# Next sequence's qkv projections and the normaliser matmuls moved into the phase units, with the last product on VectorE

## The chip, the cores and the metric

The kernel runs on one core of one Trainium2 chip. The metric is the device time of one launch in microseconds (us). TensorE is called PE below (PEld is its weight load), VectorE DVE, ScalarE ACT, GpSimd POOL, and SyncE SP.

## What is computed

Four residual layers are applied to x (8 sequences, 1024 positions, 256 channels, float32), each to a layer norm of x:

```python
x = x + _L0_attn_a_ref(_layernorm(x), ...)   # adds x again inside: qkv = x @ Wqkv, 11 gathered offsets, conv, linear attention
x = x + _L0_ffn_ref(_layernorm(x), ...)      # sigmoid(xr @ Wr) * (relu(xk @ Wk)**2 @ Wv)
x = x + _L0_attn_b_ref(_layernorm(x), ...)   # the "phase" layer, below
x = x + _L0_ffn_ref(_layernorm(x), ...)
```

The phase layer is the one that the change touches:

```python
phi = k_val[..., None] * theta                   # 32 kernels x 8 channels x 8 angles
re_k, im_k = jnp.cos(phi), jnp.sin(phi)
p_w = jnp.exp(log_p + log_tw)
den = jnp.cumsum(p_w[..., 0], axis=1)
num_re = jnp.cumsum(p_w[..., None] * re_k, axis=1)
num_im = jnp.cumsum(p_w[..., None] * im_k, axis=1)
# times 1/den, combined with q_re and q_im, summed over the 8 angles
y = jax.nn.silu((y_re + y_im).reshape(b, l, DIM_K))
return y @ W_out
```

## The kernel before

Everything stands in SBUF channel by position. A loop of each engine runs over the 8 sequences; per sequence come `ripple` (the first layer), `ffn(0)`, `phase`, `ffn(1)`. The order on each engine is the order in which its block is written, and engines meet only through semaphores. An engine that waits holds back all that stands behind it.

The 2048 combinations of kernel, channel and angle of the phase layer are cut into 16 **units** of 128 rows by 1024 positions; two units (`mh` 0 and 1) make a **rep** (0 to 7). For unit n:

- ACT writes the rounded angle into PSUM banks 0 and 1 (`rounded`, L796), DVE subtracts it (`turn`, L1197), ACT makes the absolute value and the two sines (L841, L842, L844).
- PE spreads the weight ratio of the rep over 128 rows into PSUM banks 2 and 3 (`spread_ratio`, L1638), once a rep, after the rep before has been scanned.
- DVE runs two scans of 1024 positions (L1257), which are the two cumulative sums, in a ring of five buffers.
- POOL multiplies each by the query (L608).
- PE sums over the angles into PSUM banks 6 and 7 (`head_sums`, L1657), for units 0 to 7 into the result of channel half c = 0, for 8 to 15 into that of c = 1. A unit's buffer is free again when its `head_sums` is done (`y_psum`).

DVE stands in the order turn of unit n+1, scans of unit n. ACT ends each unit with the rounding of unit n+2, and then with what tables at the top of the file give it: below this place is called **ACT's place n**, the one behind unit n's sines.

Beside that, the phase layer carries the start of the next sequence's first layer (the hoisted work): `normalise_next` on ACT (L660), `turn_next` (transposes on PE, L1373, into banks 4 and 5), `evacuate_hhT` on ACT (L667), and 12 projections `qkv(seq + 1, n)` on PE (L1386, banks 4 and 5 in turn), each copied to SBUF by `qkv_out` on ACT (L682). Projection n waits until projection n-2 has been copied out. They come in two halves, 0 to 5 and 6 to 11, and the second half needs the second `turn_next`.

When the units are done, the **tail** follows: four `normalizers(n)` on PE (L1668) spread 1/den over the rows of y, ACT copies y out of PSUM (`sums_out`, L834), DVE multiplies (L1264), ACT makes the tanh (L863), DVE makes y * (1 + tanh) (L1269), PE multiplies by `w_out` (L1716, order c = 0 for pairs 0 and 1, then c = 1 for them, then pairs 2 and 3), and DVE adds the result to the residual (L1125).

Of the kernel before, what the change touches and what calls it, by code (L numbers as in the profile page):

```python
# [15 lines left out]
P = 128  # L16
NSEQ, S, C = 8, 1024, 256
# [34 lines left out]
NORMED_AFTER = {5: (0, 1), 7: (2, 3)}  # L52
TURNED_AFTER = (4, 14)
QKV_AFTER = {6: (0, 1), 8: (2, 3), 12: (4, 5), 15: (6, 7)}
NEXT_AFTER = {2: (0, 1), 3: (2, 3), 5: (4, 5), 7: (6, 7)}
# [99 lines left out]
def build(nc, w, k, x_dram, out_dram):  # L155
# [4 lines left out]
    with ctx:  # L160
# [257 lines left out]
        prod_im = sem("prod_im", NUNIT)  # L418
        y_psum = sem("y_psum", 2 * 8)
        y_sb = sem("y_sb", 4)  # L420
# [94 lines left out]
        def _(pool):  # L515
# [83 lines left out]
            def phase(seq):  # L599
                for n in range(NUNIT):  # L600
                    rep, mh = unit(n)
                    g = num_ring[n % NNUM]
                    for part, scanned, done in ((0, num_re_ready, prod_re), (1, num_ready, prod_im)):
                        q = 2 * mh + part
                        if rep == 0:
                            pool.wait_ge(z_sb, nth(seq, z_sb, 5 + 2 * q + 2))
                        pool.wait_ge(scanned, nth(seq, scanned, n + 1))
                        pool.tensor_tensor(g[:, part], g[:, part], qpT[:, q], ALU.mult).then_inc(done, 1)  # L608
                    if n in ADD_AT:
                        add_normed(seq + 1, ADD_AT.index(n))  # L610
# [17 lines left out]
        def _(act):  # L628
# [200 lines left out]
            def phase_units(seq):  # L829
                def sums_out(c):  # L830

                    for hf in range(2):
                        act.wait_ge(y_psum, nth(seq, y_psum, 8 * c + 8))
                        act.activation(yT[:, c, HALF * hf:HALF * hf + HALF], PS[:, 6 + hf], ACT.Copy)\  # L834
                            .then_inc(y_sb, 1)
# [21 lines left out]
                qkv_out(seq + 1, range(8, 12))  # L857
# [45 lines left out]
        def _(dve):  # L903
# [265 lines left out]
            def phase(seq):  # L1169
# [73 lines left out]
                for n in range(NUNIT):  # L1243
# [12 lines left out]
                    for a, done in ((0, num_re_ready), (1, num_ready)):  # L1256
                        dve.tensor_tensor_scan(g[:, a], flat, trig_ring[n % 3][:, a], 0.0, ALU.mult, ALU.add)\  # L1257
                            .then_inc(done, 1)
                for c in range(NC):
                    for n in (2 * c, 2 * c + 1):  # L1260
# [3 lines left out]
                        dve.tensor_tensor(y, y, PS[:, n], ALU.mult).then_inc(yn_ready, 1)  # L1264
# [49 lines left out]
            with dve.Fori(0, NSEQ) as seq:  # L1314
# [13 lines left out]
                between(seq, 3, lambda tp: residual(seq, 2, tp, wout_psum, 4 + tp))  # L1328
# [6 lines left out]
        def _(pe):  # L1335
# [253 lines left out]
            def phase(seq):  # L1589
# [52 lines left out]
                def head_sums(units):  # L1642
# [5 lines left out]
                    for part in range(2):  # L1648
                        if part == 0:
                            pe.wait_ge(prod_re, nth(seq, prod_re, units[-1] + 1))  # L1650
                        else:
                            pe.wait_ge(prod_im, nth(seq, prod_im, units[-1] + 1))
                        for hf in range(2):
                            for n in units:
# [5 lines left out]
                                if part == 1 and hf == 1:  # L1660
                                    mm.then_inc(y_psum, 1)

                def normalizers(n):

                    c, hf = n // 2, n % 2
                    for b in range(2):
                        q = 2 * hf + b
                        last = pe.matmul(PS[:, n, 256 * b:256 * b + 256], kernelof[:, q, c], den_inv,  # L1668
# [15 lines left out]
                for rep in range(1, NREP):  # L1684
# [3 lines left out]
                    if rep in (1, 6):  # L1688
                        turn_next(seq + 1, rep // 6)
                    for n in NEXT_AFTER.get(rep, ()):  # L1690
# [3 lines left out]
                qkv(seq + 1, 8)  # L1694
                qkv(seq + 1, 9)
# [4 lines left out]
                head_sums((13, 14))  # L1700
                qkv(seq + 1, 10)
                qkv(seq + 1, 11)
                pe.wait_ge(num_ready, nth(seq, num_ready, NUNIT))
                normalizers(2)
                normalizers(3)
                head_sums((15,))

                for c, tp in ((0, 0), (0, 1), (1, 0), (1, 1), (0, 2), (1, 2), (0, 3), (1, 3)):
                    if c == 0 and tp == 0:
                        pe.wait_ge(qkv_sb, nth(seq + 1, qkv_sb, 12))  # L1710
# [3 lines left out]
                    for t in range(2):  # L1714
                        a = P * (2 * tp + t)
                        last = pe.matmul(PS[:, 4 + tp, C * t:C * t + C], yT[:, c, a:a + P], w_out[:, c, :],  # L1716
# [68 lines left out]
```

## Time and profile before

| | before |
|---|---|
| median of 3 runs | 2548.91 us (2546.91 to 2549.14) |
| profiled execution | 2552.35 us, of which the program's span 2550.6 us |
| mean granted TensorE clock | 0.926 |
| busy share of the span | PE 80%, DVE 76%, ACT 48%, POOL 38% |

The span goes from the first to the last instruction. The shares are means over stages with different limits, so the stages around the change have to be read apart. Times of rows below are in us from the start of the span; most are of the third of the eight sequences, whose units run from 844.97 to 932.29.

### The profile page before, as it was taken

The page shows a single profiled execution, that of the slowest core. Times are in us where ns is not written, and L with a number is a line of the kernel's source. Part 1 is how long each engine was busy: PE and PEld are TensorE (multiplying, and loading weights), DVE is VectorE, ACT ScalarE, POOL GpSimd, SP SyncE. Part 2 cuts the span into 40 slices and gives each one's busy share as a digit, 9 for nine tenths or more (in the row PEclk, how much of TensorE's full clock was granted, in tenths as well). Part 3 has the DMA queues.
Part 4 walks back from the last instruction along what each step waited for, and adds up shares of the span by engine and source line. Part 5 has one row for each costly group of instructions (what it writes and reads, how often), then busy time and mean ns, then how long its engine had stood idle before and what let it go on. Part 6 is the DMA issues. An engine that isn't in the chain of part 4 may idle for free. (4 is left out here: it accounts for less than half of the span.)

```text
span 2550.6 us, 23440 instructions
## 1 busy us (share of the span) xinstructions
PE 2037.2 (80%) x7248; PEld 976.8 (38%) x7248; DVE 1928.2 (76%) x2550; ACT 1236.1 (48%) x1763; POOL 980.5 (38%) x542
## 2 busy tenths in 40 slices
PE   5887878878788787886888878788787887978778
PEld 2352243522445233452344423444243442534324
DVE  3878858697676976769777796777957689587894
ACT  4227642376424854148531584316843168332683
POOL 3334802257032660417504084041830429213391
PEclk9998989989899999998999988999899998999989
DMA  3002000030000300012000210002100020000200
GB/s 98 1 17 58 9 18 1 17 66 0 18 1 17 66 1 18 1 34 49 1 18 1 54 29 1 19 0 58 25 1 18 17 50 17 1 18 17 50 17 17
DMA packets 36228, 58.59 MB, mean 23 GB/s; under 512 B 7200, under 2 KB 26912, under 8 KB 36064
## 3 DMA queue, kind: packets, MB, share of 16 engines
q1 hardware_dynamic: 36064, 56.60, 8.9%
q8 instruction: 78, 1.28, 0.2%
q14 instruction: 86, 0.70, 0.1%
HBM read 14.64 MB, written 8.39 MB: 9 GB/s over the span
## 5 line engine op out<-in xcount | busy, mean ns | idle before, releaser
L608 POOL TENSOR_TENSOR arena<-arena 128x1024 f32<-128x1024 f32 x208 | 485.9, 2359 | 288.0 <-DVE arena L1257 266.7
L595 POOL TENSOR_TENSOR arena<-arena 128x1024 f32<-128x1024 f32 x96 | 227.6, 2375 | 697.7 <-DVE arena L1058 598.3
L1257 DVE TENSOR_TENSOR_SCAN arena<-PS,arena 128x1024 f32<-128x1024 f32 x144 | 321.2, 2271 | 7.1 <-PE PS L1638 7.0
L1657 PE MATMUL PS<-arena,phasesum 128*32 128x512 f32 x832 | 304.0, 616 | 0.0
L1403 PE MATMUL PS<-arena,headsum 128*32 128x512 f32 x672 | 191.6, 659 | 93.6 <-DVE arena L960 93.6
L641 ACT ACTIVATE h<-xs,neg_mr,rstd 128x256 f32<-128x256 f32 x192 | 99.6, 589 | 320.1 <-DVE neg_mr L944 320.1
L1386 PE MATMUL PS<-arena,wqkv 128*128 128x512 f32 x432 | 226.5, 674 | 30.2 <-ACT arena L667 22.0
L960 DVE TENSOR_TENSOR arena<-arena 128x1024 f32<-128x1024 f32 x168 | 201.3, 1245 | 3.8
L796 ACT ACTIVATE PS<-arena,theta 128x1024 int32<-128x1024 f32 x128 | 142.8, 1116 | 116.5 <-DVE h L1197 58.9
L1353 PE MATMUL PS<-hT,w_in_q 128*128 128x512 f32 x256 | 141.7, 700 | 45.4 <-ACT arena L806 45.4
L1062 DVE TENSOR_TENSOR arena<-PS,arena 128x1024 f32<-128x1024 f32 x112 | 133.9, 1221 | 49.3 <-PE PS L1487 38.6
L576 POOL TENSOR_TENSOR veps<-mv,eps 128x4 f32<-128x4 f32 x48 | 9.6, 201 | 407.9 <-DVE mv L915 407.9
L1564 PE MATMUL PS<-arena,wk 128*128 128x512 f32 x256 | 135.3, 678 | 27.4 <-DVE arena L1137 27.4
L1386 PEld LDWEIGHTS PS<-arena,wqkv 128*128 128x128 f32 x432 | 90.2, 217 | 157.1 <-issue 111.9
L1257 DVE TENSOR_TENSOR_SCAN arena<-PS,h 128x1024 f32<-128x1024 f32 x64 | 142.8, 2272 | 1.5 <-PE PS L1638 1.5
L1657 PEld LDWEIGHTS PS<-arena,phasesum 128*32 128x32 f32 x832 | 68.3, 113 | 179.3 <-issue 168.3
L1514 PE MATMUL PS<-arena,ident 128*128 128x512 f32 x256 | 122.2, 599 | 12.6 <-DVE arena L1050 11.3
L1403 PEld LDWEIGHTS PS<-arena,headsum 128*32 128x32 f32 x672 | 41.9, 115 | 221.6 <-DVE arena L960 155.5
L1362 PE MATMUL PS<-wr,arena 128*128 128x256 f32 x512 | 123.5, 397 | 0.0
L682 ACT ACTIVATE arena<-PS 128x512 f32<-128x512 f32 x108 | 60.3, 588 | 126.0 <-PE PS L1386 126.0
L1487 PE MATMUL PS<-arena,spread 96*128 96x512 bf16 x352 | 105.0, 391 | 19.1 <-DVE arena L1058 11.6
L608 POOL TENSOR_TENSOR hT<-hT,arena 128x1024 f32<-128x1024 f32 x48 | 112.2, 2356 | 13.9 <-DVE hT L1257 13.9
(187 smaller groups left out, 4048.0 us busy)
## 6 DMA issues: line engine op xcount, KB each, us to landing
arena<-arena SPq DMA_DIRECT2D x256, 128.0 KB, 2.4
x_in<-in_x_dram SPq DMA_DIRECT2D x9, 1024.0 KB, 5.3
out_dram<-arena SPq DMA_DIRECT2D x8, 1024.0 KB, 4.8
wqkv<-in_Wqkv_dram SPq DMA_DIRECT2D x1, 768.0 KB, 6.8
kernelof<-const_kernelof_dram SPq DMA_DIRECT2D x1, 512.0 KB, 6.1
xs<-in_W_in_q_dram SPq DMA_DIRECT2D x1, 512.0 KB, 8.6
mask<-const_mask_dram SPq DMA_DIRECT2D x1, 384.0 KB, 6.0
arena<-const_spread_dram SPq DMA_DIRECT2D x1, 384.0 KB, 6.8
```

The source lines that it names most:

```text
L595: pool.tensor_tensor(prods[:, u % NPROD], prods[:, u % NPROD], prods[:, (u - 1) % NPROD], ALU.add)\
L608: pool.tensor_tensor(g[:, part], g[:, part], qpT[:, q], ALU.mult).then_inc(done, 1)
L796: act.activation(whole, zdup[:, slot].rearrange("p (b n) -> p b n", b=2), ACT.Copy, scale=theta[:, n:n + 1]).then_inc(turn_rounded, 1)
L960: dve.tensor_tensor(prods[:, u % 4], qT[:, :, a:a + HALF], kT[:, :, b:b + HALF], ALU.mult).then_inc(qk_prod, 1)
L1062: dve.tensor_tensor(dst, PS[:, pair:pair + 2], vT[:, :, b:b + HALF], ALU.mult)\
L1257: dve.tensor_tensor_scan(g[:, a], flat, trig_ring[n % 3][:, a], 0.0, ALU.mult, ALU.add)\
L1353: last = pe.matmul(PS[:, bank], weight[:, c], src[:, c, a:a + HALF], start=(c == 0), stop=(c == NC - 1))
L1362: last = pe.matmul(PS[:, bank, C * t:C * t + C], src[:, c, a:a + P], weight[:, c, :], start=(c == 0), stop=(c == NC - 1))
L1386: last = pe.matmul(PS[:, 4 + n % 2], wqkv[:, c, col:col + P], hhT[:, c], start=(c == 0), stop=(c == NC - 1))
L1403: mm = pe.matmul(PS[32 * j:32 * j + 32, 0], headsum[:, s, c], prods[:, u % 4, c], start=(o < NJ and c == 0), stop=(o == last_o and c == NC ...
L1564: mm = pe.matmul(PS[:, 4 + 2 * hf + m], wk[:, c, P * m:P * m + P], xkT[:, c, HALF * hf:HALF * hf + HALF], start=(c == 0), stop=(c == NC - 1))
L1657: mm = pe.matmul(PS[a:a + 32, 6 + hf], phasesum[:], num_ring[n % NNUM][:, part, HALF * hf:HALF * hf + HALF], start=(mh == 0 and part == 0) ...
```

## The change

Only order, engine and PSUM banks change; the matmuls and their operands are the same.

- **Projections and transposes.** PE makes all 12 projections between the spreads of reps 1 to 7 (`FILLS_FIRST` ahead of a rep's head sums, `FILLS_LAST` behind them), and the second `turn_next` stands in rep 4, between the sums of units (5, 6) and 7. ACT copies them out at its places 4 to 14 (`QKV_AFTER`), and `NORMED_AFTER` and `TURNED_AFTER` come earlier with them. Before, projections 8 to 11 stood behind rep 7, in the tail, and their copies behind unit 15.
- **Normalisers.** All four stand ahead of the sums of units 13 and 14, those of c = 1 now in banks 4 and 5 (`INVERSE_BANK`). So `w_out` writes to banks 2, 3, 6 and 7 (`WOUT_BANK`).
- **Last product.** The second product of unit 15 is made by DVE behind its last scan, with a semaphore of its own (`last_im`).
- **y by halves.** The copy of the first half of y waits only for the sums of that half (`y_first`).

```diff
-NORMED_AFTER = {5: (0, 1), 7: (2, 3)}
-TURNED_AFTER = (4, 14)
-QKV_AFTER = {6: (0, 1), 8: (2, 3), 12: (4, 5), 15: (6, 7)}
-NEXT_AFTER = {2: (0, 1), 3: (2, 3), 5: (4, 5), 7: (6, 7)}
+FILLS_FIRST = {2: (1,), 5: (7,), 6: (9,)}
+FILLS_LAST = {1: (0,), 2: (2, 3), 3: (4, 5), 4: (6,), 5: (8,), 6: (10, 11)}
+SECOND_TURN = (5, 6)
+NORMED_AFTER = {4: (0,), 5: (1,), 7: (2, 3)}
+TURNED_AFTER = (3, 9)
+QKV_AFTER = {4: (0,), 5: (1,), 6: (2, 3), 8: (4, 5), 11: (6, 7), 12: (8,), 13: (9,), 14: (10, 11)}
+INVERSE_BANK = (0, 1, 4, 5)
+WOUT_BANK = (2, 3, 6, 7)
...
+                        if (n, part) == (NUNIT - 1, 1):
+                            break
...
-                        act.wait_ge(y_psum, nth(seq, y_psum, 8 * c + 8))
+                        if hf == 0:
+                            act.wait_ge(y_first, nth(seq, y_first, c + 1))
+                        else:
+                            act.wait_ge(y_psum, nth(seq, y_psum, 8 * c + 8))
...
-                qkv_out(seq + 1, range(8, 12))
...
+                dve.wait_ge(num_ready, nth(seq, num_ready, NUNIT))
+                g = num_ring[(NUNIT - 1) % NNUM][:, 1]
+                dve.tensor_tensor(g, g, qpT[:, 2 * NMH - 1], ALU.mult).then_inc(last_im, 1)
...
-                        dve.tensor_tensor(y, y, PS[:, n], ALU.mult).then_inc(yn_ready, 1)
+                        dve.tensor_tensor(y, y, PS[:, INVERSE_BANK[n]], ALU.mult).then_inc(yn_ready, 1)
...
+                        elif units[-1] == NUNIT - 1:
+                            pe.wait_ge(last_im, nth(seq, last_im, 1))
...
+                                elif part == 1 and n % (NUNIT // 2) == NUNIT // 2 - 1:
+                                    mm.then_inc(y_first, 1)
...
-                    if rep in (1, 6):
-                        turn_next(seq + 1, rep // 6)
-                    for n in NEXT_AFTER.get(rep, ()):
+                        turn_next(seq + 1, 0)
+                    for n in FILLS_FIRST.get(rep, ()):
                         qkv(seq + 1, n)
                     for units in SUMS_AFTER[rep]:
                         head_sums(units)
-                qkv(seq + 1, 8)
-                qkv(seq + 1, 9)
+                        if units == SECOND_TURN:
+                            turn_next(seq + 1, 1)
+                    for n in FILLS_LAST.get(rep, ()):
+                        qkv(seq + 1, n)
...
-                head_sums((13, 14))
-                qkv(seq + 1, 10)
-                qkv(seq + 1, 11)
-                pe.wait_ge(num_ready, nth(seq, num_ready, NUNIT))
+                pe.wait_ge(qkv_sb, nth(seq + 1, qkv_sb, 12))
                 normalizers(2)
                 normalizers(3)
+                head_sums((13, 14))
                 head_sums((15,))
```

How this moves PE's instructions is seen at two places. The first is rep 2, between the spreads of reps 2 and 3. Of before, with the spread first (`repof`), then projections 0 and 1 (`wqkv`, two matmuls each), then the sums of units 1 and 2 (`phasesum`), then the spread of rep 3:

```order
L1638 MATMUL PS<-arena,repof 128x512 [waits num_ready]
L1638 MATMUL PS<-arena,repof 128x512
...
L1386 MATMUL PS<-arena,wqkv 128x512 [waits hhT_ready]
L1386 MATMUL PS<-arena,wqkv 128x512 x3
...
L1657 MATMUL PS<-arena,phasesum 32x512 [waits prod_re]
L1657 MATMUL PS<-arena,phasesum 32x512 x3
L1657 MATMUL PS<-arena,phasesum 32x512 [waits prod_im]
L1657 MATMUL PS<-arena,phasesum 32x512 x3
...
L1638 MATMUL PS<-arena,repof 128x512 [waits num_ready]
```

Of the change, at the same place, with the end of projection 0 ahead of the spread of rep 2 (line numbers are those of the changed file):

```order
L1399 MATMUL PS<-arena,wqkv 128x512
L1649 REGISTER_ALU
L1651 MATMUL PS<-arena,repof 128x512 [waits num_ready]
L1651 MATMUL PS<-arena,repof 128x512
L1399 MATMUL PS<-arena,wqkv 128x512 x2
...
L1672 MATMUL PS<-arena,phasesum 32x512 [waits prod_re]
L1672 MATMUL PS<-arena,phasesum 32x512 x3
...
L1399 MATMUL PS<-arena,wqkv 128x512 [waits qkv_sb]
L1399 MATMUL PS<-arena,wqkv 128x512
...
L1399 MATMUL PS<-arena,wqkv 128x512 [waits qkv_sb]
L1399 MATMUL PS<-arena,wqkv 128x512
...
L1651 MATMUL PS<-arena,repof 128x512 [waits num_ready]
```

Projection 0 has moved ahead of the spread of rep 2, 1 alone stands ahead of the sums, and projections 2 and 3, each with a wait for ACT's copy, have come in ahead of the spread of rep 3.

The second place is PE's tail, from the sums of units 11 and 12 on. Of before:

```order
L1657 MATMUL PS<-arena,phasesum 32x512 [waits prod_im]
L1657 MATMUL PS<-arena,phasesum 32x512 x3
...
L1386 MATMUL PS<-arena,wqkv 128x512 [waits qkv_sb]
...
L1668 MATMUL PS<-arena,kernelof 128x256 [waits den_step,turn_ready]
...
L1657 MATMUL PS<-arena,phasesum 32x512 [waits prod_re]
L1657 MATMUL PS<-hT,phasesum 32x512
...
L1386 MATMUL PS<-arena,wqkv 128x512 [waits qkv_sb]
...
L1668 MATMUL PS<-arena,kernelof 128x256 [waits num_ready]
L1668 MATMUL PS<-arena,kernelof 128x256 x3
L1657 MATMUL PS<-arena,phasesum 32x512 [waits prod_re]
...
L1716 MATMUL PS<-w_out,arena 128x256 [waits ys_ready,qkv_sb]
```

Of the change:

```order
L1672 MATMUL PS<-arena,phasesum 32x512 [waits prod_im]
L1672 MATMUL PS<-arena,phasesum 32x512 x3
...
L1685 MATMUL PS<-arena,kernelof 128x256 [waits den_step,turn_ready]
...
L1685 MATMUL PS<-arena,kernelof 128x256 [waits qkv_sb]
L1685 MATMUL PS<-arena,kernelof 128x256 x3
...
L1672 MATMUL PS<-arena,phasesum 32x512 [waits prod_re]
L1672 MATMUL PS<-hT,phasesum 32x512
...
L1672 MATMUL PS<-arena,phasesum 32x512 [waits last_im]
L1672 MATMUL PS<-arena,phasesum 32x512
L1732 MATMUL PS<-w_out,arena 128x256 [waits ys_ready,num_ready]
```

Four projections (8 to 11) have left the tail, and the normalisers of c = 1 no longer wait for the last scan.

The third place is ACT's tail in the change, behind the copies of projections 10 and 11 and the sines of unit 15 (before, six projection copies stood between those sines and the same table load):

```order
L852 ACTIVATE arena<-arena 128x1024 [waits turn_ready]
L853 ACTIVATE arena<-arena 128x1024
L855 ACTIVATE arena<-arena,half_pi 128x1024 [waits abs_ready]
L873 ACT_TABLE_LOAD
L873 ACTIVATE arena<-arena 128x512 [waits yn_ready] x2
...
L845 ACTIVATE arena<-PS 128x512 [waits y_first]
L845 ACTIVATE arena<-PS 128x512 [waits y_psum]
```

Nothing but the sines of unit 15 is ahead of the table load now, and the wait belongs to the activation behind it.

## Rows read from the trace of the kernel before

**Rows 1.** Units, then tail: length, busy PE, PEld, DVE, ACT, POOL; clock; DMA, GB/s.

```profile
844.97:932.29 87.32, 66.02 (x183) 21.18 (x184) 86.74 (x47) 69.50 (x80) 76.38 (x33) 0.88 0.10 22
932.29:952.18 19.89, 19.02 (x66) 9.04 (x65) 5.25 (x10) 7.13 (x11) 2.82 (x2) 1.00 0.00 0
```

**Rows 2.** DVE in the tail: start, duration, line, names, idle before.

```profile
927.85 4.44 DVE L1257 TENSOR_TENSOR_SCAN arena<-PS,arena 128x1024 f32<-128x1024 f32 x2
934.99 0.69 DVE L1264 TENSOR_TENSOR arena<-arena,PS 128x512 f32<-128x512 f32 x1 [2.70 <-PE PS L1668]
...
945.54 1.29 DVE L1269 SCALAR_TENSOR_TENSOR arena<-arena 128x512 f32<-128x512 f32 x2 [9.00 <-ACT arena L863]
948.88 1.29 DVE L1264 TENSOR_TENSOR arena<-arena,PS 128x512 f32<-128x512 f32 x2 [2.04 <-ACT arena L834]
...
952.18 0.69 DVE L1125 TENSOR_TENSOR xs<-xs,PS 128x512 f32<-128x512 f32 x1 [0.62 <-PE PS L1716]
```

**Rows 3.** Groups of two tail lines over all eight sequences.

```profile
L1264 DVE TENSOR_TENSOR arena<-arena,PS 128x512 f32<-128x512 f32 x32 | 21.3, 686 | 39.3 <-PE PS L1668 23.0 <-ACT arena L834 16.3
...
L1269 DVE SCALAR_TENSOR_TENSOR arena<-arena 128x512 f32<-128x512 f32 x32 | 20.7, 688 | 72.8 <-ACT arena L863 72.0
```

**Rows 4.** PE in the tail.

```profile
926.76 3.63 PE L1657 MATMUL PS<-arena,phasesum 128*32 128x512 f32 x16
930.32 3.70 PE L1386 MATMUL PS<-arena,wqkv 128*128 128x512 f32 x8
933.86 1.89 PE L1668 MATMUL PS<-arena,kernelof 128*128 128x256 f32 x8
...
944.59 3.62 PE L1657 MATMUL PS<-arena,phasesum 128*32 128x512 f32 x8
948.14 1.99 PE L1716 MATMUL PS<-w_out,arena 128*128 128x256 f32 x8
```

**Rows 5.** ACT in the tail.

```profile
943.59 1.28 ACT L863 ACT_TABLE_LOAD   x1
944.88 1.15 ACT L863 ACTIVATE arena<-arena 128x512 f32<-128x512 f32 x2
948.25 1.08 ACT L834 ACTIVATE arena<-PS 128x512 f32<-128x512 f32 x2 [2.22 <-PE PS L1657]
```

**Rows 6.** POOL: the products of unit 14, then of unit 15.

```profile
925.83 4.67 POOL L608 TENSOR_TENSOR hT<-hT,arena 128x1024 f32<-128x1024 f32 x2 [0.87 <-DVE hT L1257]
930.46 4.65 POOL L608 TENSOR_TENSOR arena<-arena 128x1024 f32<-128x1024 f32 x2
```

**Rows 7.** PE, the second stretch of `w_out` (c = 1), in the tail.

```profile
951.01 1.35 PE L1716 MATMUL PS<-w_out,arena 128*128 128x256 f32 x5 [0.87 <-DVE arena L1269]
```

**Rows 8.** DVE within the units: the scans of units 1 and 2.

```profile
850.52 4.46 DVE L1257 TENSOR_TENSOR_SCAN arena<-PS,arena 128x1024 f32<-128x1024 f32 x2
...
856.07 4.46 DVE L1257 TENSOR_TENSOR_SCAN arena<-PS,h 128x1024 f32<-128x1024 f32 x2
```

**Rows 9.** ACT within the units: places 4 and 5.

```profile
868.35 1.06 ACT L667 ACTIVATE arena<-PS 128x512 f32<-128x512 f32 x2
...
872.85 1.12 ACT L796 ACTIVATE PS<-arena,theta 128x1024 int32<-128x1024 f32 x1 [0.51 <-DVE arena L1197]
```

**Rows 10.** PE in reps 2 and 3: projections 0 and 1, the spread of rep 3.

```profile
869.47 5.28 PE L1386 MATMUL PS<-arena,wqkv 128*128 128x512 f32 x8 [2.71 <-ACT arena L667]
...
878.24 0.60 PE L1638 MATMUL PS<-arena,repof 96*128 96x512 bf16 x2
```

**Rows 11.** PE alone in one stretch of rep 2: busy, granted clock, DMA.

```profile
869.30:872.70 3.40, 3.23 (x4) 0.50 0.45 96
```

**Rows 12.** DVE in the sixth sequence: scan 6 behind its longest wait.

```profile
1812.91 2.29 DVE L1257 TENSOR_TENSOR_SCAN arena<-PS,arena 128x1024 f32<-128x1024 f32 x1 [1.83 <-PE PS L1638]
```

**Rows 13.** Line L1257 over the span: idle time before it, times.

```profile
  PE PS L1638: 8.5, 12
```

**Rows 14.** Line L960, DVE products with both operands in SBUF: shortest, median, longest (ns).

```profile
L960 DVE TENSOR_TENSOR arena<-arena x168: 1211/1218/1746, 50.8 to 2273.3; 128x1024 f32<-128x1024 f32 x168
```

More of the change, by code:

```diff
@@ L417, in build @@
         prod_re = sem("prod_re", NUNIT)
-        prod_im = sem("prod_im", NUNIT)
+        prod_im = sem("prod_im", NUNIT - 1)
+        last_im = sem("last_im", 1)
         y_psum = sem("y_psum", 2 * 8)
+        y_first = sem("y_first", 2)
         y_sb = sem("y_sb", 4)
@@ L1327, in _ @@
                 phase(seq)
-                between(seq, 3, lambda tp: residual(seq, 2, tp, wout_psum, 4 + tp))
+                between(seq, 3, lambda tp: residual(seq, 2, tp, wout_psum, WOUT_BANK[tp]))
                 ffn(seq, 1)
@@ L1667, in normalizers @@
                         q = 2 * hf + b
-                        last = pe.matmul(PS[:, n, 256 * b:256 * b + 256], kernelof[:, q, c], den_inv,
+                        last = pe.matmul(PS[:, INVERSE_BANK[n], 256 * b:256 * b + 256], kernelof[:, q, c], den_inv,
                                          start=True, stop=True)
@@ L1709, in phase @@
                     if c == 0 and tp == 0:
-                        pe.wait_ge(qkv_sb, nth(seq + 1, qkv_sb, 12))
+                        pe.wait_ge(num_ready, nth(seq, num_ready, NUNIT))
                     if c == 0 and tp >= 2:
@@ L1715, in phase @@
                         a = P * (2 * tp + t)
-                        last = pe.matmul(PS[:, 4 + tp, C * t:C * t + C], yT[:, c, a:a + P], w_out[:, c, :],
+                        last = pe.matmul(PS[:, WOUT_BANK[tp], C * t:C * t + C], yT[:, c, a:a + P], w_out[:, c, :],
                                          start=(c == 0 and t == 0), stop=(c == NC - 1 and t == 1))
```

## The prediction

> **What bounds the kernel now.** Three views, in this order. The busy times by stretch show two different limits within one sequence [rows 1]. In the units DVE is busy 86.74 of 87.32 us: only DVE's order and its waits count there. In the tail, from the end of the last scan (called E, 932.29) to the first residual add, DVE is busy 5.25 of 19.89 us and PE 19.02 of 19.89: PE is the bound there, at a granted clock of 1.00 (2.4 GHz). The rest of the sequence (203.32 us by the profile, from 952.18 to the next units at 1155.50) is not touched. The timeline of the tail gives the chain. Behind the sums of units 11 and 12 (926.76) PE makes, without a gap, projections 8 and 9, two normalisers, the sums of 13 and 14, projections 10 and 11, two normalisers, and the sums of 15, which end at 948.25, where ACT starts to copy y [rows 4, 5]. DVE waits for each of them [rows 2], and the groups over all sequences say that it is so eight times: 23.0 us for the normalisers, 16.3 for the copies of y, 72.0 for the tanh, so 2.9, 2.0 and 9.0 us a sequence [rows 3]. The tanh waits for nothing but ACT, which stands in the projection copies until 943.59. Third, DVE's waits in the units: 8.5 us in 12 places, all for the spread [rows 13].
>
> **The tail, step by step (times against E).** PE first.
> - Before, a pair of projections stood ahead of the sums of 11 and 12 too. A pair is 3.70 us [rows 4], so these sums start at 926.76 - 3.70 = 923.06, E - 9.2, and end 3.56 us later (926.76 to 930.32), at E - 5.7.
> - Four normalisers, two per 1.89 us [rows 4]: to E - 1.9. They wait for turn 15 and for the last projection copy (ACT's place 14, before unit 15's sines); both are over by then.
> - Sums of 13 and 14 need POOL's products of unit 14. These end at 925.83 + 4.67 = 930.50, E - 1.8 [rows 6], and only the second half of the sums needs the last of them. So E - 1.9 to E + 1.7.
> - Sums of 15: 3.66 us from their start to ACT's copy (944.59 to 948.25) [rows 4, 5]: y is whole at E + 5.3. Before: 948.25, E + 15.96. **PE's part is 10.7 us.**
> - First half of y: it is ready at the third of the four matmuls, a quarter of 3.6 us earlier, at E + 4.4.
>
> Behind it, before, 2.76 us passed from the start of the copies to `w_out` on c = 1 (948.25 to 951.01): two copies, 1.08, then product, tanh, product [rows 2, 5, 7]. Now the first copy is over at E + 5.0 and the second (0.6 us, half of 1.08, rounded up) at E + 5.9; DVE's product (0.69) lies behind the second copy; the tanh of the first half takes 0.6, to E + 6.5; DVE's last product 0.69, to E + 7.2. PE has `w_out` on c = 0 until E + 5.3 + 1.99 = E + 7.3 [rows 4], the same time. So c = 1 starts at E + 7.3 against 951.01, E + 18.7: **11.4 us less.** The residual add follows 1.17 us later in both [rows 2, 7].
>
> The chain of c = 0 has to fit beside this. DVE's added product is a multiplication with both operands in SBUF, like the 1218 ns median of the score products [rows 14]. It starts at E, and POOL is then in unit 15's first product until 930.46 + 2.33 = 932.79, E + 0.5 [rows 6]. No product of this size overlaps a POOL product in the units, so I bound its price: 1.22 alone, and 1.75, the longest of that group [rows 14], beside POOL. I take 1.75, since it does start beside POOL. Then two products (1.4) to E + 3.2, tanh of both (1.15, begun after the first) to E + 3.8, two last products to E + 4.6. PE asks for the first of these at E + 5.3, so there is 0.7 to 1.3 us of cover, and at 1.22 nothing changes. The PE sums need the added product only for their second half, at E + 3.5. POOL would have made it by 930.46 + 4.65, E + 2.8, so moving it gains nothing here and costs nothing. The table load (1.28) [rows 5] stands behind the sines of unit 15 and ahead of the activation that waits, so it is over before E + 2; if it waited too, c = 0 would come 0.6 us after PE asks: that is the upper end of the tail's unknown. Range of the tail's gain: 10.7 (nothing from the halves) to 11.9.
>
> One rule of the Trainium skill is against the added product: "SBUF — State Buffer", section "SBUF: two separate sides", says that a VectorE instruction with two SBUF inputs and a GpSimd one that reads SBUF exclude each other for their whole length. By it the product begins at E + 0.5 and ends at E + 1.75, the same as the longest row; the tail would still come out at 11.4. What hangs on it is only how much cover c = 0 has.
>
> **The units, step by step.** They cost nothing only if DVE does not wait. A unit takes 5.55 us (850.52 to 856.07) [rows 8]. T is a unit's scan start.
> - **ACT.** With 1.06 in place 4 it still waited 0.51 for DVE ahead of the next rounding [rows 9]. The largest place now holds one normalise and one copy, which I count as the pair of copies in rows 5 with some 0.06 more, 1.14: 0.4 left. The four copies that come in from the tail, 2.2 us, lie in places 12 to 14, alone or as a pair. Free, with that slack as cover; a place over 1.55 would delay the scan by the excess.
> - **PE.** The spread of the next rep can start 4.5 us after T of an odd unit (its scans take 4.46) and takes 0.6; the scan behind it starts at T + 5.55. So PE may be late by 0.4 us. Between two spreads lie 11.1 us, and the fullest one (rep 4) holds two blocks of sums of 3.6, a projection of 1.85 and a spread of 0.6 [rows 4, 10], 9.7 us at full clock, which leaves 1.4 for eight small transposes. There projection 6 waits for ACT's place 9, which is over at T9 + 2.3 (0.1, rounding 1.12, copies 1.06 [rows 9]); it ends at T9 + 4.2, and the spread at T9 + 5.1: not late by 0.4. Projection 0 (place 3) and projection 3 (place 5) are in the same position; 8 and 11 wait for one copy only and have 0.6 more. In time, but with no more than 0.4 to 0.7 us of margin at three places.
> - **What goes.** The wait of DVE at unit 6 went up to 1.83 us [rows 12]. It came about because PE stood idle 2.71 us ahead of projections 0 and 1, then ran them at a granted clock of 0.50 (1.2 GHz; 5.28 instead of 3.70) [rows 10, 11], and the sums and the spread of rep 3 (878.24) came late. Now projections 0 and 1 lie right behind other work, and the sums of 1 and 2 are done some 2.5 us earlier. The 12 waits make 8.5 us in all; those at unit 6 are most of it.
> - **What may come.** The same at other places: a projection at 1.2 GHz takes 3.4 instead of 1.85 us, so at the three narrow places the scan would be 0.9 to 1.2 us late. PE now has one idle stretch of about 3 us (rep 3: spread 0.6, sums 3.6, two projections 3.7, of 11.1), and shorter ones. I take a gain of 0.5 us a sequence, between -2 (two such waits) and +1.1 (all 8.5 gone).
>
> **Sum.** 8 x (11.4 + 0.5) = 95 us. The profiled execution took 2552.35 (span 2550.6), 3.4 above the median 2548.91. So 2457 for a profile and **2454 us** for the median. A change within 0.2% (5 us) would not be told from none.
>
> **The rivals.**
> 1. *Late spreads (gain smaller).* PE's order is stiff: each projection waits for ACT's copy, and the spread stands behind it. For it: the margins of 0.4 us, and the 1.83 us seen [rows 12]. Against: PE has fewer idle stretches. With two waits of 1.8 us a sequence and nothing gone: 8 x (11.4 - 3.6) = 62, so 2487. Chance 0.12. The Trainium skill, "TensorE: Matmul & The Clock Gate", "HAM oscillation", warns that idle gaps bring the slow clock back again and again; the 0.50 of rows 11 agrees, and by that rule it is this rival, or the forecast where the gaps are filled.
> 2. *The c = 0 chain or the halves bind in the tail.* Tanh, table load or DVE's product are later than worked out, 2 us a sequence: 2470. Chance 0.10.
> 3. *Given back later.* The FFN behind the tail would start at another granted clock, or the load of x be late. 203.32 us are untouched and everything in them hangs on the residual; half the gain lost: 2502. Chance 0.04.
> 4. *Slower.* All seven spreads of a sequence come late. At 1.83 us each, 12.8 us against 11.4: 8 x 1.4 slower, 2560. It decides from 1.6 us on average at all seven; only one of seven is late by that much now. Chance 0.02.
> 5. *No change*, because something unseen holds the tail: 0.01.
>
> **How the numbers follow.** The forecast has 0.71. Its own range is 2444 (11.9 and 1.1, 104 us) to 2474 (10.7 and -1.3). This also takes in rival 2, and leaves 0.19 out; so 2444 to 2474 is the range. Faster: all but rivals 4, 5 and a part of 3: 0.97. Same 0.01, slower 0.02.
>
> **What would show it.** Right: from E to the first residual add about 8.5 us instead of 19.9; PE's last sums of unit 15 at E + 1.7; DVE's tanh wait gone from 9 to under 1 us; units 86.5 to 87 us long. Wrong: waits of DVE for the spread above 1 us at units 4, 6 or 10, ACT waiting for PE in places 9 or 14, or an added product over 2 us.

## The result, and the profile after

The changed kernel takes **2455.20 us** (median of 4 runs, 2451.71 to 2457.17) against 2548.65 for the kernel before (4 runs, 2546.91 to 2549.14). The ratio is **0.9629, 95% interval 0.9617 to 0.9640**: 93.5 us less. The forecast was 2454.0, within 2444 to 2474. The profiled execution took 2457.17 with a span of 2455.4, against 2552.35 and 2550.6.

The first reading is by stretch. These are the windows of the kernel after in its third sequence (columns as in [rows 1]): the units, the tail, and the rest up to the next units.

```profile
821.56:909.50 87.94, 73.32 (x220) 24.54 (x222) 86.84 (x47) 72.72 (x85) 76.43 (x33) 0.94 0.10 22
909.50:917.62 8.12, 8.04 (x29) 3.61 (x26) 6.74 (x10) 3.58 (x6) 0.53 (x1) 1.00 0.00 1
917.62:1120.44 202.82, 164.75 (x653) 89.75 (x652) 147.30 (x260) 75.23 (x126) 39.90 (x30) 0.94 0.09 23
```

The tail is 8.12 us long instead of 19.89, and PE is busy in 8.04 of it: PE is still its bound. In the units PE is now busy 73.32 us instead of 66.02, and DVE 86.84 of 87.94, so DVE is still the bound there. This one sequence's units are 0.6 us longer than before (87.94 against 87.32); over all eight sequences the units are 1.1 us shorter. The same stretches over all eight sequences, added up from such windows of both profiles (the rest lies between two sequences, so there are seven; all in us):

| | up to the first scan | units | tail | rest | behind the last tail | span |
|---|---|---|---|---|---|---|
| before | 221.5 | 703.1 | 159.1 | 1425.1 | 41.8 | 2550.6 |
| after | 221.2 | 702.0 | 65.0 | 1424.7 | 42.4 | 2455.4 |
| difference | -0.3 | -1.1 | -94.1 | -0.4 | +0.6 | -95.2 |

All of the gain is in the tail, 11.76 us a sequence. The tail in detail is the same sequence's timeline (start, duration, line, names, idle before). E is 909.50 here. DVE:

```profile
905.06 4.45 DVE L1267 TENSOR_TENSOR_SCAN arena<-PS,arena 128x1024 f32<-128x1024 f32 x2
909.54 1.57 DVE L1271 TENSOR_TENSOR arena<-arena 128x1024 f32<-128x1024 f32 x1
911.04 1.27 DVE L1277 TENSOR_TENSOR arena<-arena,PS 128x512 f32<-128x512 f32 x2
912.41 1.29 DVE L1282 SCALAR_TENSOR_TENSOR arena<-arena 128x512 f32<-128x512 f32 x2
914.26 0.69 DVE L1277 TENSOR_TENSOR arena<-arena,PS 128x512 f32<-128x512 f32 x1 [0.56 <-ACT arena L845]
915.12 0.69 DVE L1277 TENSOR_TENSOR arena<-arena,PS 128x512 f32<-128x512 f32 x1 [0.17 <-ACT arena L845]
915.73 1.47 DVE L1282 SCALAR_TENSOR_TENSOR arena<-arena 128x512 f32<-128x512 f32 x2
917.63 0.69 DVE L1135 TENSOR_TENSOR xs<-xs,PS 128x512 f32<-128x512 f32 x1 [0.44 <-PE PS L1732]
```

PE and ACT beside it:

```profile
903.74 3.72 PE L1685 MATMUL PS<-arena,kernelof 128*128 128x256 f32 x16
...
910.86 3.60 PE L1672 MATMUL PS<-arena,phasesum 128*32 128x512 f32 x8
914.38 7.53 PE L1732 MATMUL PS<-w_out,arena 128*128 128x256 f32 x32
```

```profile
903.86 1.28 ACT L873 ACT_TABLE_LOAD   x1
911.75 1.23 ACT L873 ACTIVATE arena<-arena 128x512 f32<-128x512 f32 x2 [6.61 <-DVE arena L1277]
913.63 0.60 ACT L845 ACTIVATE arena<-PS 128x512 f32<-128x512 f32 x1 [0.66 <-PE PS L1672]
914.49 0.60 ACT L845 ACTIVATE arena<-PS 128x512 f32<-128x512 f32 x1 [0.26 <-PE PS L1672]
```

Against [rows 2, 4, 5]: DVE's waits of 2.70, 9.00 and 2.04 us have become nothing, 0.1 and 0.56. PE's sums of unit 15 begin at E + 1.4 instead of E + 12.3, y is copied at E + 4.1 and E + 5.0 instead of E + 16.0, and `w_out` runs on c = 0 and c = 1 in one piece of 7.53 us. The groups over the span answer to [rows 3, 13]: the line of the first tail product, the added product, and the waits ahead of the scans (L1267 was L1257).

```profile
L1277 DVE TENSOR_TENSOR arena<-arena,PS 128x512 f32<-128x512 f32 x32 | 21.2, 681 | 5.9 <-ACT arena L845 5.9
...
L1271 DVE TENSOR_TENSOR arena<-arena 128x1024 f32<-128x1024 f32 x8 | 12.5, 1567 | 0.3
```

What ended the idle time ahead of the scans (us, times):

```profile
  issue: 4.8, 8
  PE PS L1651: 2.1, 6
```

The 39.3 us ahead of that product are 5.9, and the tanh's 72.8 are 1.6. The scans still wait, 6.9 us in 14 places where it was 8.5 in 12, but elsewhere: no unit 6 waits any more, and unit 10 waits 0.47 to 0.66 us in all eight sequences. The profile calls that wait "issue", which is a wait for nothing that it shows; but in the lines below the scan of unit 10 starts at 878.30, 0.09 us behind the end of its spread (877.61 + 0.60). The cause stands in PE's timeline of reps 3 to 5, with the scan of unit 10 on DVE below it:

```profile
865.43 0.60 PE L1651 MATMUL PS<-arena,repof 96*128 96x512 bf16 x2 [3.31 <-DVE arena L1267]
865.96 5.32 PE L1672 MATMUL PS<-arena,phasesum 128*32 128x512 f32 x16
871.22 1.09 PE L1386 MATMUL PS<-ident,arena 128*128 128x128 f32 x8
872.24 3.62 PE L1672 MATMUL PS<-arena,phasesum 128*32 128x512 f32 x8
875.79 1.99 PE L1399 MATMUL PS<-arena,wqkv 128*128 128x512 f32 x4
877.61 0.60 PE L1651 MATMUL PS<-arena,repof 96*128 96x512 bf16 x2
...
878.30 4.47 DVE L1267 TENSOR_TENSOR_SCAN arena<-PS,arena 128x1024 f32<-128x1024 f32 x2 [0.65 <-issue]
```

The window over the middle of the sums (columns as above; the clock is the third figure from the end):

```profile
867.30:870.60 3.30, 3.30 (x10) 0.69 (x8) 3.30 (x2) 3.30 (x6) 2.44 (x2) 0.55 0.00 0
```

PE stands idle for 3.31 us ahead of the spread of rep 4. The middle of the sums behind it then runs at a granted clock of 0.55, mostly the 1.2 GHz level, and the sums take 5.32 us instead of 3.63 (as many sums in [rows 4]); projection 6 comes late, and the spread of rep 5 behind it.

### The profile page after: what moved, and what is told of

Its sections match the earlier page's. It is cut to its first block and busy times, and to the rows that moved or that the text cites. A ratio compares the mean times of both kernels' runs of the same rounds, so it can differ in the third digit from the quotient of the medians.

```text
span 2455.4 us, 23528 instructions
## 1 busy us (share of the span) xinstructions
PE 2015.6 (82%) x7248; PEld 961.7 (39%) x7248; DVE 1940.3 (79%) x2558; ACT 1233.4 (50%) x1763; POOL 962.8 (39%) x534
## 5 line engine op out<-in xcount | busy, mean ns | idle before, releaser
L616 POOL TENSOR_TENSOR arena<-arena 128x1024 f32<-128x1024 f32 x200 | 467.9, 2361 | 284.6 <-DVE arena L1267 263.2
L601 POOL TENSOR_TENSOR arena<-arena 128x1024 f32<-128x1024 f32 x96 | 227.7, 2376 | 696.5 <-DVE arena L1068 597.0
L1267 DVE TENSOR_TENSOR_SCAN arena<-PS,arena 128x1024 f32<-128x1024 f32 x144 | 321.3, 2272 | 5.9 <-issue 4.8
L1399 PE MATMUL PS<-arena,wqkv 128*128 128x512 f32 x432 | 215.7, 631 | 37.0 <-ACT arena L690 27.9
L1267 DVE TENSOR_TENSOR_SCAN arena<-PS,h 128x1024 f32<-128x1024 f32 x64 | 142.9, 2273 | 1.5 <-PE PS L1651 1.5
L1399 PEld LDWEIGHTS PS<-arena,wqkv 128*128 128x128 f32 x432 | 79.4, 196 | 159.8 <-issue 85.3
L1500 PE MATMUL PS<-arena,spread 96*128 96x512 bf16 x352 | 105.0, 391 | 19.1 <-DVE arena L1068 11.6
L1144 DVE TENSOR_TENSOR arena<-hT 128x512 f32<-128x512 f32 x64 | 44.0, 688 | 92.5 <-ACT hT L656 92.5
```

What stands on the lines that cost most here:

```text
L601: pool.tensor_tensor(prods[:, u % NPROD], prods[:, u % NPROD], prods[:, (u - 1) % NPROD], ALU.add)\
L1399: last = pe.matmul(PS[:, 4 + n % 2], wqkv[:, c, col:col + P], hhT[:, c], start=(c == 0), stop=(c == NC - 1))
```

## The experiments

My theory was the prediction's: the tail is PE's, the projections that left it are worth 10.7 us a sequence, the halves of y 0.7, DVE's product nothing. The rivals: the product and the halves bind in the tail, spreads come late, or the gain is given back later. Each kernel below starts from the changed kernel or from the one before; tails and units are sums over eight sequences as in the table above, and E is taken in the third sequence.

**POOL makes the last product again** (from the changed kernel):

```diff
-                dve.wait_ge(num_ready, nth(seq, num_ready, NUNIT))
-                g = num_ring[(NUNIT - 1) % NNUM][:, 1]
-                dve.tensor_tensor(g, g, qpT[:, 2 * NMH - 1], ALU.mult).then_inc(last_im, 1)
```

with POOL making it behind its first product of unit 15 and signalling `last_im`.

> The changed kernel, but POOL makes unit 15's second product again (behind its first), and signals last_im. My theory: PE asks for that product only at E + 3.2 (E is the end of the last scan), and POOL, whose first product ends at E + 0.5, gives it at E + 2.9; DVE's chain for c = 0 only gets more room. So from E to the first residual add 8.1 us as before, and the time stays at 2455 (within 3 us). Rival: the engine change is a part of the gain; then the tail is over 1 us longer in each sequence, 2463 or more.

Measured 2456.47 us (5 runs), ratio 0.9632 (0.9619 to 0.9645), tail 65.0 as with the change. DVE, third sequence:

```profile
907.36 1.26 DVE L1274 TENSOR_TENSOR arena<-arena,PS 128x512 f32<-128x512 f32 x2
908.72 2.71 DVE L1279 SCALAR_TENSOR_TENSOR arena<-arena 128x512 f32<-128x512 f32 x2
...
912.19 0.69 DVE L1274 TENSOR_TENSOR arena<-arena,PS 128x512 f32<-128x512 f32 x1 [0.77 <-ACT arena L845]
...
915.56 0.69 DVE L1135 TENSOR_TENSOR xs<-xs,PS 128x512 f32<-128x512 f32 x1 [0.44 <-PE PS L1729]
```

DVE is free earlier, but its last two products on c = 0 now lie beside POOL's and take 2.71 us instead of 1.29. Neither reaches PE, and the result is as expected: the new product on DVE has no part in the gain.

**y copied only when it is whole** (from the changed kernel):

```diff
-                        if hf == 0:
-                            act.wait_ge(y_first, nth(seq, y_first, c + 1))
-                        else:
-                            act.wait_ge(y_psum, nth(seq, y_psum, 8 * c + 8))
+                        act.wait_ge(y_psum, nth(seq, y_psum, 8 * c + 8))
```

> The changed kernel, but both copies of y wait for all sums of that channel half, as before the change. My theory: the copies on ACT, DVE's product, tanh and product behind the last sums are on the path as soon as PE is done; w_out on c = 1 starts 2.8 us after the last sums (E + 7.8 instead of E + 7.0), the tail is 0.8 us longer, the time 2461 to 2462. Rival: w_out on c = 0, which keeps PE until E + 6.9, covers the later copy: no change, 2455.

Measured 2466.08 us, ratio 0.9669 (0.9656 to 0.9682), span 2463.2. Its tail's window (E = 910.41):

```profile
910.41:919.32 8.91, 8.04 (x29) 3.61 (x26) 6.64 (x10) 3.54 (x6) 0.53 (x1) 1.00 0.00 1
```

ACT and PE in it:

```profile
915.40 1.09 ACT L842 ACTIVATE arena<-PS 128x512 f32<-128x512 f32 x2 [1.52 <-PE PS L1669]
916.75 1.23 ACT L870 ACTIVATE arena<-arena 128x512 f32<-128x512 f32 x2 [0.27 <-DVE arena L1274]
...
918.16 2.21 PE L1729 MATMUL PS<-w_out,arena 128*128 128x256 f32 x9 [0.87 <-DVE arena L1279]
```

PE waits 0.87 us for c = 1 again, as in [rows 7], and the tail is 0.79 longer: the halves are worth 6.3 us over eight sequences, on the path and not beside it. The expectation was right in the tail and too low in the time (2461 to 2462). The span grew by 7.8 and the median by 10.9. The 3.1 between these two come from which execution was profiled: of the change the slowest of four (2457.17), here the fastest of five (2464.98). Of the 7.8, 6.3 are the tail, and the units, the rest and the stretch up to the first scan grew by 0.5 to 0.9 each.

**The projections alone** (from the kernel before, with the tables of the change, its normalisers, tail product and copies as before):

```diff
-NEXT_AFTER = {2: (0, 1), 3: (2, 3), 5: (4, 5), 7: (6, 7)}
+FILLS_FIRST = {2: (1,), 5: (7,), 6: (9,)}
+FILLS_LAST = {1: (0,), 2: (2, 3), 3: (4, 5), 4: (6,), 5: (8,), 6: (10, 11)}
...
-                qkv(seq + 1, 8)
-                qkv(seq + 1, 9)
...
-                qkv(seq + 1, 10)
-                qkv(seq + 1, 11)
```

> The kernel before, with the projections, transposes and their copies moved into the units as in the change, and nothing else (normalisers 2 and 3 still wait for the last scan, banks as before, POOL's last product, no halves). My theory: the gain is PE time taken out of the tail. The sums of 15 start at E + 1.9 instead of E + 1.4, the halves' 0.8 us are missing, so the tail is 9.4 us against 8.1 and 19.9, the time 2465 (2462 to 2469). Rival: the normalisers moved ahead of the last scan carry a good part; then the tail is 11 us or more and the time 2478 or more.

Measured 2470.53 us (4 runs), ratio 0.9685 (0.9670 to 0.9700), span 2471.4. The tail's window (E = 912.32):

```profile
912.32:921.93 9.61, 8.74 (x31) 4.73 (x30) 6.47 (x10) 3.54 (x6) 2.83 (x2) 1.00 0.00 1
```

PE in it:

```profile
912.41 1.99 PE L1669 MATMUL PS<-arena,kernelof 128*128 128x256 f32 x8
914.34 3.62 PE L1658 MATMUL PS<-arena,phasesum 128*32 128x512 f32 x8
917.89 1.99 PE L1716 MATMUL PS<-w_out,arena 128*128 128x256 f32 x8
```

So of the 11.76 us a sequence, 10.28 come with the projections (19.89 to 9.61), 0.79 with the halves, and 0.70 are left for the normalisers of c = 1, which here still wait for the last scan (912.41) and push the sums of 15 back: they start at E + 2.02, with the change at E + 1.36. The same 0.70 lies between this tail and that of the kernel before this one (8.91), which has the normalisers moved but no halves. What PE was relieved of behind the spread of rep 7 is three pairs of projections, 6 to 11, each 3.5 to 3.6 us from its start to that of the next block in the kernel before, 10.7 together; 10.28 of it shows. The tail came near the expectation (9.61 against 9.4); the time was 5.5 above it, outside the range, and in the profiled execution the rest of the sequences is 4.5 longer (1429.2 instead of 1424.7).

**The tail's edits alone** (from the kernel before: DVE's product and the halves, no projection moved):

```diff
+                dve.wait_ge(num_ready, nth(seq, num_ready, NUNIT))
+                g = num_ring[(NUNIT - 1) % NNUM][:, 1]
+                dve.tensor_tensor(g, g, qpT[:, 2 * NMH - 1], ALU.mult).then_inc(last_im, 1)
...
+                                elif part == 1 and n % (NUNIT // 2) == NUNIT // 2 - 1:
+                                    mm.then_inc(y_first, 1)
```

> The kernel before, with only DVE's last product and the copy by halves; projections, normalisers and banks as before. My theory: PE's stretch from 926.76 to 948.2 stays, so only the halves show, 0.8 us a sequence: the tail 19.1 us, the time 2542 (2540 to 2545). Rival: the engine change gives time as well, 2 us or more a sequence, 2533 or less.

Measured 2547.77 us (10 runs) beside 2551.37 for the kernel before on the same chip, ratio 0.9989 (0.9980 to 0.9998), span 2545.6. The window: 

```profile
931.26:950.35 19.09, 19.00 (x66) 9.03 (x65) 6.92 (x10) 7.17 (x11) 0.54 (x1) 1.00 0.01 1
```

The tail is 0.80 shorter (19.09, expected 19.1), the same as the halves gave with the projections gone: the two parts add up without touching each other. The time missed the expectation of 2540 to 2545. Eight tails give 6.3 us, and the medians differ by 3.6; in the profiled executions 5.0 us are left, since the rest of the sequences is 1.7 longer, the units 1.3 shorter and the two ends together 0.9 longer.

**PE's load put back** (from the changed kernel; the matmuls of two normalisers, twice over ahead of themselves, results overwritten by the same values):

```diff
+                for _ in range(2):
+                    for n in (2, 3):
+                        for b in range(2):
+                            pe.matmul(PS[:, INVERSE_BANK[n], 256 * b:256 * b + 256],
+                                      kernelof[:, 2 * (n % 2) + b, n // 2], den_inv, start=True, stop=True)
                 normalizers(2)
```

> The changed kernel with two more pairs of normaliser matmuls (3.65 us, results overwritten by the real ones) ahead of normalisers 2 and 3. My theory: PE is the tail's bound from the spread of rep 7 on, so each us of PE there is a us of time: tail 11.7 us instead of 8.1, time 2484 (2482 to 2486). Rival: PE is held by POOL's products or DVE's product by now, which end at E - 1.8 and E + 1.6; then part of it is covered and the tail grows by 2 us or less, 2471 or less.

Measured 2486.03 us, ratio 0.9753 (0.9738 to 0.9767). PE's added work and ACT's first copy of y:

```profile
911.18 3.62 PE L1722 MATMUL PS<-arena,kernelof 128*128 128x256 f32 x16
...
922.69 0.60 ACT L845 ACTIVATE arena<-PS 128x512 f32<-128x512 f32 x1 [4.12 <-PE PS L1672]
```

The window of the tail (E = 915.11):

```profile
915.11:926.69 11.58, 11.49 (x44) 5.12 (x43) 6.73 (x11) 3.58 (x6) 0.53 (x1) 1.00 0.00 1
```

3.62 us of matmuls ahead of E lengthen the tail by 3.45 us (8.12 to 11.58, and 27.6 in all). That is all of it: the block behind the added one starts 3.45 us after it (at 914.63), since its matmuls begin a little before the last ones have ended. The time was expected at 2484 (2482 to 2486). Nothing else in the tail has slack to take it: PE is its bound, shown by adding as well as by taking away.

The next three go at what was *not* gained in the units.

**Projection 6 behind the next spread** (from the changed kernel), so that the spread of rep 5 doesn't wait for it:

```diff
-FILLS_FIRST = {2: (1,), 5: (7,), 6: (9,)}
-FILLS_LAST = {1: (0,), 2: (2, 3), 3: (4, 5), 4: (6,), 5: (8,), 6: (10, 11)}
+FILLS_FIRST = {2: (1,), 5: (6, 7), 6: (9,)}
+FILLS_LAST = {1: (0,), 2: (2, 3), 3: (4, 5), 5: (8,), 6: (10, 11)}
```

> The changed kernel with projection 6 moved from ahead of the spread of rep 5 to right behind it. In the changed kernel that spread comes 1.0 us late and DVE waits 0.5 to 0.65 us at unit 10, its longest wait. My theory: PE is over-full in rep 4 (sums, transposes, sums, projection), and 2 us less there remove the wait; no new one, since PE has over 3 us of slack in rep 5. Units 87.2 to 87.3 us instead of 87.75, time 2451 (2449 to 2453). Rival: the wait comes from ACT's place 9, or turns up again at the spread of rep 6: units as long as now, 2455.

Measured 2456.62 us, ratio 0.9641 (0.9628 to 0.9654). Its PE in the fourth sequence:

```profile
1162.56 5.32 PE L1672 MATMUL PS<-arena,phasesum 128*32 128x512 f32 x16
...
1168.84 3.62 PE L1672 MATMUL PS<-arena,phasesum 128*32 128x512 f32 x8
1173.14 0.60 PE L1651 MATMUL PS<-arena,repof 96*128 96x512 bf16 x2 [0.68 <-DVE hT L1267]
```

The slow sums are still there, but the spread now waits for its own scan and not for the projection, and the units take 696.5 us instead of 702.0: 5.5 less, a little more than expected (87.1 a sequence against 87.2 to 87.3). The time did not follow: the rest of the sequences is 3.5 longer (1428.2), and the median is no lower than the change's, though the profiled execution, the fastest of five, has a span 2.7 us shorter. The expectation was right in the place and wrong in the time (2449 to 2453).

**The idle stretch filled** (from the changed kernel; projection 5 is made twice, so PE's idle time ahead of rep 4's spread is shorter):

```diff
-                for c in range(NC):
+                for _ in range(2 if n == 5 else 1):
+                    for c in range(NC):
```

> The changed kernel with projection 5 computed twice (same operands, same bank, the second overwriting the first), so that PE's idle stretch ahead of the spread of rep 4 shrinks from 3.3 to some 1.5 us. The sums behind that spread ran at a granted clock of 0.50 and took 5.3 instead of 3.6 us. Theory A: the idle stretch brings the slow clock, and the slow clock the wait at unit 10; then the sums take 3.6 us, the wait falls to 0 to 0.1, time 2451 in spite of the added work. Theory B: rep 4 is over-full even at full clock; the wait stays at 0.5 or more, 2455. If the slow stretch only moves to a later place, the wait is in between.

Measured 2459.72 us (2454.82 to 2466.63), ratio 0.9657 (0.9643 to 0.9671). PE in the third sequence:

```profile
858.47 5.42 PE L1400 MATMUL PS<-arena,wqkv 128*128 128x512 f32 x12
...
865.49 0.60 PE L1652 MATMUL PS<-arena,repof 96*128 96x512 bf16 x2 [1.60 <-DVE arena L1267]
866.02 3.63 PE L1673 MATMUL PS<-arena,phasesum 128*32 128x512 f32 x16
```

The window that answers to the one of the changed kernel:

```profile
867.30:870.60 3.30, 3.30 (x20) 1.32 (x16) 3.30 (x2) 3.30 (x6) 2.43 (x2) 1.00 0.00 0
```

With 1.60 us idle in place of 3.31 the same sums take 3.63 us at a granted clock of 1.00, and DVE's wait at unit 10 is gone in all eight sequences (units 696.3). So the wait comes from the idle stretch and then the low clock, together with projection 6 standing ahead of the spread: taking away either ends it. PE's extra 1.8 us in its place cost nothing there. The time missed the 2451 of theory A: the units gained 5.7, but the stretch up to the first scan, where projection 5 is made twice as well, is 3.1 longer (224.3) and the rest 1.6. These are from the fastest of the five executions (2454.82); what made the others up to 11.8 us longer stands in no profile here.

**Both together** (from the changed kernel):

```diff
+FILLS_FIRST = {2: (1,), 5: (6, 7), 6: (9,)}
...
+                for _ in range(2 if n == 5 else 1):
```

> The changed kernel with projection 6 behind the spread of rep 5 and projection 5 computed twice. Theory: the units are as short as with either alone, 87.0 on average (no wait at unit 10 is left to remove), tail 8.1, so a span of 2452 (2450 to 2455); timed 1 to 5 us less than the changed kernel beside it. Rival: either edit removed only a part, and together the units fall under 86.7.

Measured 2462.52 us (2460.90 to 2464.86), ratio 0.9653 (0.9640 to 0.9667), span 2463.1. The expectation (a span of 2450 to 2455) failed. The units are 697.2, no shorter than with either alone, as expected. The low clock isn't gone from them, though: the mean is 0.94 in the third sequence, as with the change, but it now falls some 10 us later (0.50 from 881.20 to 884.50, 55 us into the units, with the change 45 us), where no scan waits for it. The stretch up to the first scan is 3.8 longer, and the rest went up to 1433.6. The windows of this kernel show where (units, rest, and the phase projections of the next sequence):

```profile
825.84:913.04 87.20, 74.78 (x224) 25.76 (x226) 86.75 (x47) 72.73 (x85) 76.47 (x33) 0.94 0.10 22
921.16:1126.18 205.02, 167.39 (x653) 90.61 (x653) 147.28 (x260) 75.50 (x126) 39.94 (x30) 0.93 0.09 22
1102.90:1109.80 6.90, 5.21 (x20) 1.77 (x20) 4.25 (x7) 4.77 (x10) 0.00 (x0) 0.51 0.01 2
```

PE there:

```profile
1104.59 3.78 PE L1366 MATMUL PS<-hT,w_in_k 128*128 128x512 f32 x4 [2.64 <-ACT hT L656]
```

A window over the same matmuls in the changed kernel, and their line:

```profile
1100.00:1106.80 6.80, 6.15 (x28) 2.64 (x29) 5.87 (x10) 5.54 (x12) 0.00 (x0) 1.00 0.00 0
```

```profile
1100.65 1.99 PE L1366 MATMUL PS<-hT,w_in_k 128*128 128x512 f32 x4 [2.64 <-ACT hT L656]
```

In the change's sixth sequence:

```profile
1996.33 3.50 PE L1366 MATMUL PS<-hT,w_in_k 128*128 128x512 f32 x4 [2.63 <-ACT hT L656]
```

The wait ahead of these matmuls is 2.6 us in all three, yet the granted clock is 0.51, 1.00 and 0.55 there, and the same four take 3.78, 1.99 and 3.50. The third sequence of the change is one of its two best: in the other five the four take 2.79 to 3.50. With both edits they take 3.78 in six of seven sequences and 1.99 in the last. Over seven sequences that is 19.1 us with the change and 24.7 here, 5.6 of the 8.9 by which the rests grew. So the rest got longer at a stretch that nobody edited, and more than the units won (4.8).

**The change once more**, beside these:

> The changed kernel as it is, beside the one with projection 6 later, on one chip. In profiles the two differ by 5.5 us in the units (702.0 and 696.5 in all eight) and by 2.7 us in the span; the timed medians of separate jobs were 2455.2 and 2456.6. Theory: 2455 here (2452 to 2458), the difference between the two in the 3.5 us that the stretch outside units and tail varies with the granted clock.

Measured 2454.82 us (2453.07 to 2458.79), ratio 0.9626 (0.9612 to 0.9639), units 701.9, tail 65.0, rest 1424.6. So the growth of the rest isn't seen where the change itself is run again. On this chip the kernel with both edits took 2462.52, 7.7 more; the one with projection 6 later was not run on it, and the 1.4 us between its median and the change's can't be told from nothing. None of the variants is faster than the change by what can be measured.

## Why the prediction was right, point by point

- **The bound.** Right, and shown both ways: taking the projections off PE gave 10.28 us a sequence, and matmuls of 3.62 us put back cost 3.45.
- **The tail's terms.** PE's part was set at 10.7; with y copied whole it is 19.89 - 8.91 = 10.98. The halves were set at 0.7 and gave 0.79. The sum of 11.4 came out at 11.76, 94.1 us instead of 91.2. The part that was too small is PE's start: the sums of 15 began at E + 1.36 and not at E + 1.7, and `w_out` at E + 4.88 and not at E + 5.3. From there to the residual add it took 3.25 us, as worked out (8.5 - 5.3 = 3.2). Part of it is that my chain added durations, while each block starts a little before the one ahead has ended: the sums of 15 start at 910.86 and take 3.60, yet `w_out` starts at 914.38, 0.08 earlier, and four such blocks stand in the chain.
- **The chain of c = 0.** It fits as worked out: DVE's last product on c = 0 ends at 913.70 (E + 4.2; I had 4.6), PE asks at 914.38. The cover is 0.7 us.
- **The added product.** 1.57 us, between the bounds of 1.22 and 1.75. It began 0.04 us behind the scan, while POOL's product had until 907.66 + 2.37 = 910.03 to run; so it was longer by 0.35 us beside 0.49 of overlap. The Trainium skill, "SBUF — State Buffer", section "SBUF: two separate sides", says that two such instructions exclude each other. The trace comes near that: by it the product would end at 910.03 + 1.22 = 911.25, and it ended at 911.11. In the kernel where POOL makes that product, two DVE products begin at 908.72, while POOL's has until 905.60 + 4.67 = 910.27 to run; they take 2.71 instead of 1.29, so 1.42 more beside 1.55 of overlap. That moving it gains nothing here and costs nothing was right: 2456.47 against 2455.20, tail 65.0 in both.
- **The table load.** Right: it began at 903.86, far ahead of the tanh at 911.75 that waits.
- **The units.** The forecast of 0.5 us a sequence (range -2 to +1.1) came out at 0.14, and the sign set for it, units of 86.5 to 87 us, wasn't met: they are 87.5 to 88.0. The wait at unit 6 went, as worked out. In its place came the one at projection 6, one of the three narrow places, in all eight sequences; so rival 1's mechanism occurred, at 0.6 us and not at 1.8. What I had wrong is how it comes about: I looked for the low clock on the projection, but it fell on the sums ahead of it, behind the very idle stretch (about 3 us foreseen, 3.31 measured) which I had found in rep 3 without asking what stands behind it. The wait stayed under the 1 us that the prediction named as a sign of being wrong.
- **Given back later** (rival 3). Not with this change: the rest is 1424.7 against 1425.1. But in the variants that edit only the units something like it is seen: the rests, some 203 us of untouched work each, grew by 1.6 to 8.9 us in sum.
- **The sum.** Two errors cancel, and that is luck: tail 2.9 us more than forecast, units 2.9 less; so 95.2 of 95 in the span. That the median is 1.2 us off says less than the terms do. The upper end of the range was added up with -1.3 us for the units, though that term's own range went to -2, and no reason was given; with -2 it would be 2479 and not 2474. Nothing hung on it here.

**Open:** what decides how long the clock is low at the phase projections of the next sequence, with the same 2.64 us of waiting ahead of them, was not settled. PE's blocks of the last 15 us ahead of them are alike in the two windows shown, so it isn't the work just before. Nor does it come with one edit alone: the clock is at 0.50 through all four matmuls in six of seven rests with both edits, in two with projection 6 later, in one with the idle stretch filled, in two with the projections alone, and in none of the change's two profiles, where it is at 1.00 in two of seven and low for a part in the others. Not known either is why, without the halves, the median rose by 10.9 us where the tails explain 6.3.

## What to carry to other kernels

When the profile shows one engine busy through a stretch and another one waiting, and the other way round next door, work that can be moved across the border can be worth nearly its full duration (here 10.28 of 10.7 us a sequence), and a sum over starts and durations gave it to within a few per cent. Check the places where the moved work stands ahead of something awaited, and count not only its own duration but that of what is ahead of it behind an idle stretch. A wait of half a microsecond that is left over in the end is not worth much if what mends it changes when PE is idle: compare the whole span by stretch, not the stretch that was mended.

## What the runs showed of the hardware that was not expected

- **The low clock can fall at another place in work that was not edited.** The rest of a sequence is the same program in all these kernels, and takes 202.8 to 205.5 us. How long PE's granted clock is at 0.50 in it doesn't give its length by itself: with the change, rests with 24.9 us of it take 202.8 and one with 20.5 us takes 203.6. Where it falls counts too. All eleven rests of 204.9 us or more have 30.7 us of it, with the phase projections of the next sequence among the work that it falls on. The Trainium skill, "TensorE: Matmul & The Clock Gate", section "HAM oscillation — how this bites in real kernels", has it that waits between bursts of matmuls bring the slow clock back at each burst. The filled stretch agrees (3.63 us for the sums behind 1.60 us of idle time, 5.32 behind 3.31); but behind the same 2.64 us wait the same four matmuls took from 1.98 to 3.78 us, within the changed kernel too (1.98 to 3.50), so the idle time just ahead doesn't decide alone.
- **Two small DVE products beside one of POOL** took 2.71 us instead of 1.29, more than twice as long, and the profile shows it as their duration and not as a wait. It cost nothing in this place.
